# Who adds the mirrored part of a real product: from ScalarE's turned copy to VectorE reading PSUM, with loads, signed copies and taps moved

### Which function is being tuned?

```python
xr = einsum('bchw,oc->bohw', x, reduce_w) + reduce_b
xr = conv3x3_depthwise(xr, dw_w) + dw_b
xr = relu(batch_norm(xr))
fft_feat = fft2(xr, norm='ortho')
attn = softmax(real(qn @ qn.T) * temperature)   # qn: rows of fft_feat, normalised
out = ifft2(attn @ real(fft_feat)).real          # depends on the even part of xr alone
gated = sigmoid(mlp(mean(xr))) * xr
fwm = ifft2(fft_feat * fft2(gated)).real
y = einsum('bchw,oc->bohw', concat([out, fwm]), post_w) + post_b + x
```

### Which lines change?

VectorE adds the mirrored even part straight from the PSUM slot (two instructions, the first column apart); ScalarE's copies `turned` and their semaphore go, and P0 and P1 on TensorE wait for VectorE's add in place of the copy. The residuals of both halves of piece k+2 are asked for after both stores of piece k. The signed copies of D1 for the first three groups are made by ScalarE, the others stay with VectorE. The early taps are 4 after A 6 and none after A 7 (before: 5 and 4), and five taps follow D4 of piece 1, between the low parts of `f` and the adds of E0.

```diff
--- before.py
+++ after.py
@@ -24,9 +24,10 @@
 CONV_ROWS = 16
 NCONV = S // CONV_ROWS
 CONV_OPS = len(TAPS) * 2
-CONV_EARLY = {("D2", 0): 4, ("D2", 1): 4, ("D2", 2): 2, ("D2", 3): 3, ("D2", 4): 3, ("D2", 5): 2, ("D2", 6): 2, ("D2", 7): 2, ("A", 6): 5, ("A", 7): 4}
+CONV_EARLY = {("D2", 0): 4, ("D2", 1): 4, ("D2", 2): 2, ("D2", 3): 3, ("D2", 4): 3, ("D2", 5): 2, ("D2", 6): 2, ("D2", 7): 2, ("A", 6): 4}
 POST_TAPS = {"E1": 1, "D4": 1, "P0": 1, "P1": 1}
 ROW_TAPS = 4
+MIRROR_ACT = 3
 LEAD_TAPS = {3: 3, 4: 3, 5: 3, 6: 3, 7: 3}
 MIDDLE = NCONV - 1
 LOWEST = sum(t // 3 < 2 for t in TAPS) * 2
@@ -115,7 +116,9 @@
 def post_taps(u):
 
     kind, i = u
-    return 0 if i == 0 and kind in ("E0", "E1") or kind == "D4" and i < 2 else POST_TAPS.get(kind, 0)
+    if u == ("D4", 1):
+        return 5
+    return 0 if i == 0 and kind in ("E0", "E1", "D4") else POST_TAPS.get(kind, 0)
 
 
 def conv_before(p):
@@ -223,7 +226,6 @@
         sq = half_sq[:].rearrange("p a b -> p (a b)")[:, 0:1024]
         im = sb("im", [P, CH])
 
-        turned = sb("turned", [P, 2, 2, CH // 2])
         attn = sb("attn", [P, CT, P])
         rdiag = sb("rdiag", [P, CT, P])
         cscale = rdiag
@@ -302,7 +304,6 @@
         w_high = sem("w_high")
         f_high = sem("f_high")
         even_mm = sem("even_mm")
-        even_out = sem("even_out")
         even_in = sem("even_in")
         small = sem("small")
         nrm_ready = sem("nrm_ready")
@@ -485,11 +486,10 @@
                         for dst, src in halves(out, b, k, half, xs[:, k % 2]):
                             sp.dma_start(dst, src).then_inc(stored[half][k % 2], 16)
 
-                        n = 2 * k + half - 1
-                        if n >= 0 and n // 2 + 2 < NCH:
-                            kb, hb = n // 2, n % 2
-                            sp.wait_ge(stored[hb][kb % 2], stored_count(kb, b))
-                            load_res(b, kb + 2, hb)
+                        if half and k + 2 < NCH:
+                            for h in range(2):
+                                sp.wait_ge(stored[h][k % 2], stored_count(k, b))
+                                load_res(b, k + 2, h)
                 for k in range(2):
 
                     for half in range(2):
@@ -626,7 +626,7 @@
                 def post_conv(i, half):
                     k = slot((f"P{half}", i), last)
                     wait_emptied(pe, ("D4", i), b, last)
-                    pe.wait_ge(even_out, 2 * i + half + 1 + 2 * NCH * b)
+                    pe.wait_ge(even_in, 2 * i + half + 1 + 2 * NCH * b)
                     for m in range(2):
                         dst, part = pslot[:, k, CH * m:CH * (m + 1)], slice(P * (2 * half + m), P * (2 * half + m + 1))
                         for t in range(CT):
@@ -821,16 +821,6 @@
                                 a = nc.scalar.activation(gexp[:, t:t + 1], psmall[:, 1 + t:2 + t], ACT.Exp,
                                                          scale=-1.0, bias=ng_b2[:, t:t + 1])
                             a.then_inc(gexp_ready, 1)
-                        if kind in ("E0", "E1"):
-                            half, n = int(kind[1]), 3 if i == 0 else 4
-                            act.wait_ge(even_mm, 2 * i + half + 1 + 2 * NCH * b)
-                            if i >= 1:
-                                act.wait_ge(even_in, 2 * i + half - 1 + 2 * NCH * b)
-                            src = pslot[:, slot((f"P{half}", i), last), :].rearrange("p (m h w) -> p m h w", m=2, w=S)
-                            dst = turned[:, half].rearrange("p m (h w) -> p m h w", w=S)
-                            nc.scalar.activation(dst[:, :, 0:n, 1:S], src[:, :, 3:(3 - n if n < 4 else None):-1, S - 1:0:-1], ACT.Copy)
-                            nc.scalar.activation(dst[:, :, 0:n, 0], src[:, :, 3:(3 - n if n < 4 else None):-1, 0],
-                                                 ACT.Copy).then_inc(even_out, 1)
                         continue
                     k = slot(u, last)
                     if kind == "T1":
@@ -854,6 +844,10 @@
                         spec = pslot[:, k, :].rearrange("p (a m c) -> p m a c", a=2, m=2)
                         nc.scalar.activation(staged[:, n % NST].rearrange("p (m a c) -> p m a c", m=2, a=2), spec,
                                              ACT.Copy).then_inc(rows_staged, 1)
+                        if i < MIRROR_ACT:
+                            mirror = half_sq[:, i % 2, :].rearrange("p (m c) -> p m c", m=3)
+                            nc.scalar.activation(mirror[:, 0:2, :], spec[:, 1, :, :], ACT.Copy,
+                                                 scale=sign[:, 0:1]).then_inc(emptied[k], 1)
                         if i == 1:
                             relu(MIDDLE, CONV_OPS * NCONV * b)
                         if i in (2, 3):
@@ -1055,9 +1049,13 @@
 
                     n = 3 if i == 0 else 4
                     dve.wait_ge(res_full[half][i % 2], res_count(i, b))
-                    dve.wait_ge(even_out, 2 * i + half + 1 + 2 * NCH * b)
-                    own = xs[:, i % 2, 2 * half:2 * half + 2, CH // 2:CH // 2 + S * n]
-                    nc.vector.tensor_tensor(own, own, turned[:, half, :, 0:S * n], ALU.add).then_inc(even_in, 1)
+                    dve.wait_ge(even_mm, 2 * i + half + 1 + 2 * NCH * b)
+                    src = pslot[:, slot((f"P{half}", i), last), :].rearrange("p (m h w) -> p m h w", m=2, w=S)
+                    dst = xs[:, i % 2, 2 * half:2 * half + 2, CH // 2:CH].rearrange("p m (h w) -> p m h w", w=S)
+                    rows = slice(3, 3 - n if n < 4 else None, -1)
+                    nc.vector.tensor_tensor(dst[:, :, 0:n, 0], src[:, :, rows, 0], dst[:, :, 0:n, 0], ALU.add)
+                    nc.vector.tensor_tensor(dst[:, :, 0:n, 1:S], src[:, :, rows, S - 1:0:-1], dst[:, :, 0:n, 1:S],
+                                            ALU.add).then_inc(even_in, 1)
 
                 for u in (order_last if last else order):
                     kind, i = u
@@ -1094,10 +1092,13 @@
                             step(nc.vector.tensor_reduce(tot[:], sums[:], AX_X, ALU.add), "tot")
                             step(nc.vector.tensor_reduce(tsq[:], ssq[:], AX_X, ALU.add), "tsq")
                     elif kind == "D1":
-                        dve.wait_ge(rows_staged, i + 1 + NG * b)
+                        if i >= MIRROR_ACT:
+                            dve.wait_ge(rows_staged, i + 1 + NG * b)
                         spec = pslot[:, k, :].rearrange("p (a m c) -> p m a c", a=2, m=2)
                         mirror = half_sq[:, i % 2, :].rearrange("p (m c) -> p m c", m=3)
-                        if row_group(i) < NG - 1:
+                        if i < MIRROR_ACT:
+                            pass
+                        elif row_group(i) < NG - 1:
                             nc.vector.tensor_scalar(mirror[:, 0:2, :], spec[:, 1, :, :], sign[:, 0:1], None,
                                                     ALU.mult).then_inc(emptied[k], 1)
                         else:
```

### Where does the old version spend its time?

How to read it: one execution, slowest core, us unless ns; L and a number is a source line. 1 busy time by engine, 2 the same in 40 slices (tenths; PEclk the granted TensorE clock), 3 DMA queues, 4 the chain that set the end, 5 groups by cost and what they waited for, 6 DMA issues and landing times. The chain is left out here.

```text
span 3580.5 us, 45779 instructions
## 1 busy us (share of the span) xinstructions
PE 3167.7 (88%) x17184; PEld 2331.5 (65%) x17184; DVE 2802.9 (78%) x3721; ACT 1919.2 (54%) x3091; POOL 1.3 (0%) x8
## 2 busy tenths in 40 slices
PE   5598998989989899898989989899898998989979
PEld 4457576675766758577575766758667586675838
DVE  6789777787878878777797877977778787788844
ACT  4555645556464563645546465564655646456352
POOL 0000000000000000000000000000000000000000
PEclk9799999999999999999999999999999999999999
DMA  4356666566665665656566565656656656565566
GB/s 143 99 164 220 188 194 200 166 208 195 197 195 174 208 201 183 212 166 211 171 208 198 182 206 169 212 186 192 201 174 203 201 186 205 175 202 193 183 188 200
DMA packets 539354, 676.37 MB, mean 189 GB/s; under 512 B 46944, under 2 KB 440320, under 8 KB 539136
## 3 DMA queue, kind: packets, MB, share of 16 engines
q1 hardware_dynamic: 539136, 673.46, 59.6%
HBM read 404.90 MB, written 268.44 MB: 188 GB/s over the span
## 5 line engine op out<-in xcount | busy, mean ns | idle before, releaser
L968 DVE SCALAR_TENSOR_TENSOR xr<-padded,dw_sb,xr 128x1024 f32<-128x1024 f32 x1024 | 1272.0, 1279 | 1.5
L831 ACT ACTIVATE turned<-pslot 128x504 f32<-128x504 f32 (+1 forms) x256 | 148.0, 578 | 653.0 <-PE pslot L525 653.0
L955 DVE TENSOR_TENSOR fxl<-xs,fxh 128x1024 fp32r<-128x1024 f32 x256 | 306.3, 1221 | 212.4 <-ACT fxh L744 212.3
L744 ACT ACTIVATE fxh<-xs 128x1024 fp32r<-128x1024 f32 x256 | 267.9, 1058 | 355.8 <-PE pslot L525 354.4
L525 PE MATMUL pslot<-fxh,wrh 128*128 128x512 f32 x1024 | 419.5, 410 | 40.7 <-DVE fxl L955 40.4
L525 PE MATMUL pslot<-eh,wah 128*128 128x256 f32 (+1 forms) x1152 | 344.0, 299 | 107.1 <-DVE xs L1194 66.0
L525 PE MATMUL pslot<-fxh,pwh 128*128 128x512 f32 x1024 | 426.0, 416 | 0.0
L1194 DVE SCALAR_TENSOR_TENSOR xs<-pslot,po_b,xs 128x512 f32<-128x512 f32 x512 | 359.9, 745 | 70.3 <-PE pslot L525 70.3
L525 PE MATMUL pslot<-fxl,pwh 128*128 128x512 f32 x1024 | 414.7, 405 | 0.0
L525 PE MATMUL pslot<-fxh,pwl 128*128 128x512 f32 x1024 | 413.7, 404 | 0.0
L525 PE MATMUL pslot<-fxl,wrh 128*128 128x512 f32 x1024 | 404.9, 395 | 0.0
(11 more groups left out here) (104 smaller groups left out, 5018.1 us busy)
## 6 DMA issues: line engine op xcount, KB each, us to landing
xs<-in_x SPq DMA_DIRECT2D x128, 1024.0 KB, 6.1
xs<-in_x SPq DMA_DIRECT2D x480, 256.0 KB, 4.1
out_y<-xs SPq DMA_DIRECT2D x480, 256.0 KB, 2.8
rows_to_columns<-staged SPq DMA_DIRECT2D x256, 256.0 KB, 3.8
cols<-rows_to_columns SPq DMA_DIRECT2D x128, 512.0 KB, 3.8
columns_to_rows<-staged SPq DMA_DIRECT2D x128, 512.0 KB, 3.0
pix<-columns_to_rows SPq DMA_DIRECT2D x128, 512.0 KB, 4.9
xs<-in_x SPq DMA_DIRECT2D x32, 192.0 KB, 4.9
```

The lines of the kernel that those rows point to most:

```text
L744: nc.scalar.activation(fxh[:, tiles, :], xs[:, k % 2, tiles, :], ACT.Copy).then_inc(x_high, 1)
L831: nc.scalar.activation(dst[:, :, 0:n, 1:S], src[:, :, 3:(3 - n if n < 4 else None):-1, S - 1:0:-1], ACT.Copy)
L955: nc.vector.tensor_tensor(fxl[:, tiles, :], xs[:, k % 2, tiles, :], fxh[:, tiles, :].bitcast(F32), ALU.subtract).then_inc(x_low, 1)
L968: nc.vector.scalar_tensor_tensor(out=conv_out(t, j), in0=conv_view(t, j, tap), scalar=dw_sb[:, t, tap:tap + 1], in1=conv_out(t, j), op0=AL ...
```

### How long did it take before?

| quantity | before |
|---|---|
| time, median of 3 runs | 3584.88 us (3583.17 to 3585.1) |
| profiled execution, own time | 3582.66 us |
| its span | 3580.5 us |
| mean granted TensorE clock | 0.956 |
| TensorE busy | 3167.7 us (88%) |
| VectorE busy | 2802.9 us (78%) |
| ScalarE busy | 1919.2 us (54%) |
| L831 `turned` copies, ScalarE | 148.0 us in 256 |
| L1060 adds of `turned`, VectorE | 171.0 us in 256, 155.0 us idle before them |
| L968 taps, VectorE | 1272.0 us in 1024, 1279 ns each |
| L1194 adds out of PSUM, VectorE | 359.9 us in 512, 745 ns each |
| L674 (T1), TensorE | 158.2 us idle before it, 86.8 of it released by VectorE L1101 |

### What was predicted before the run?

TensorE, busy for 88% of the span, was taken as the bound, so its waits count. Terms of 4.2 and 0.9 us slower and 0.7 us faster gave 4.4 us in 15 images, 66 us: 3645 us, range 3600 to 3675.

### What happened to the run time?

The kernel now needs 2.7% more time.

The changed kernel takes 3682.01 us (3678.88 to 3686.35, four runs) against 3584.53 us: ratio 1.0271, 95% interval 1.0258 to 1.0284. It is 97.5 us slower. The forecast was 3645 us, 3600 to 3675: the right way, and 7 us outside its range.

A forecast was written before the change was run, and what follows sets the result against it.

The forecast's parts named there:

- Piece 7: Last piece: P0 waits for VectorE's add behind first sums and a tap, 4.2 us of idle TensorE per image.
- the lower clock: After P0's wait at the last piece: about 1 us more, as after the 2.74 us idle time at piece 0.
- T1 and D1: After the last piece: T1 shifts by 5.5 us, less waiting for VectorE's signed copies returns part; 4.2 us slower per image.
- Piece 0: First piece: the 2.74 us wait for low parts goes, five taps delay the add; 0.9 us slower per image.
- Residual loads: Pieces: the residuals' waits of 55.4 us go, only the longer ones held up pieces; 0.7 us faster per image.
- The longer add elsewhere: Away from the first and last pieces: the longer add, estimated at 0.85 us, fits VectorE's idle time.

### Why the direction was right and the size too small

**The main cause.** The direct add moved the release of P0 and P1 from ScalarE's copy, made as soon as E was done, to an instruction in VectorE's queue. In 15 images P0 then waited 4.02 us at piece 7, behind the first sums of the next image and a tap, and 4.90 us at piece 0, behind five taps: 133.9 us of waits in all. Putting ScalarE's copies back, with everything else as changed, took 152.6 us off (3682.0 to 3529.4 us). Keeping the direct add and only moving sums and taps behind it took 136.0 us off (3546.0 us). So the order was what cost: of the 153 us, 17 remain with the direct add, and at piece 0 the first add out of PSUM still comes 1.5 us later per image there, behind the moved taps. The direct add alone in the kernel before, where no taps stand ahead of it at piece 0, cost 56.0 us; beside the other three parts it cost 152.6 us, and those three parts alone made the kernel before 55.7 us faster.

**Piece 7: right on the wait, too small on the clock.** The forecast said that P0 would wait 4.2 us there, and 4.02 were measured. With the direct add alone in the kernel before, this place alone made it 56.0 us slower. The about 1 us foreseen for the lower clock was too little: P0 and P1, 5.6 us before, took 8.0 us in one image and 7.2 in the next (1918.01 to 1926.04, and 2140.98 to 2148.20). Of this the last add out of PSUM saw little: its stretch grew by 3.92 us.

**T1 and D1: the step that failed.** The forecast counted 4.2 us slower per image for piece 7, T1 and D1 together: the next T1 5.5 us later, less what T1 no longer waits for VectorE's signed copies. It gave a price of nothing to the clock behind a later wait of T1, and that is the term that failed. Up to T1 of group 6 the count nearly held, by luck in its parts. The first T1 came 6.6 us later in one image and 5.8 in the next, and not 5.5. From there to T1 of group 6 it took 21.7 us in place of 24.0, as the wait of 4.74 us and the fallen clock at group 3 were gone: 2.3 us back and not 1.3. So T1 of group 6 began 35.8 us after the last add out of PSUM of piece 6 (1911.89 to 1947.72), and 35.0 us in the next image, against 31.6 us before. But it had waited 2.73 us in place of 1.38, since ScalarE, with the ReLU and the signed copies, was now late: its copy of D1 of group 3 to `staged` began 4.4 us after the product was done, against 1.3 us before. Behind that wait TensorE fell to 1.2 GHz: the stretch from the signed copy of group 3 to `rdiag` took 14.3 us in one image and 17.3 in the next in place of 13.0. Piece 7, T1 and D1 cost 6.3 us (3.92 - 0.21 + 2.61), and the 2.1 us over the count are 32 us in 15 images, nearly all of the 37 us that the forecast lacked. With the signed copies back on VectorE the wait was 1.37 us, the stretch 12.99 us in every image, and the kernel 41.6 us faster than changed.

ScalarE's timeline after shows that chain:

```profile
1934.11 0.73 ACT L849 ACTIVATE half_sq<-pslot,sign 128x512 f32<-128x512 f32 x1
1934.68 1.28 ACT L764 ACTIVATE xr<-xr,bn_b,bn_s 128x1024 f32<-128x1024 f32 x1
...
1937.13 1.07 ACT L828 ACTIVATE pix<-pslot 128x1024 f32<-128x1024 f32 x1
1938.04 2.05 ACT L744 ACTIVATE fxh<-xs 128x1024 fp32r<-128x1024 f32 x2
1939.93 1.07 ACT L845 ACTIVATE staged<-pslot 128x1024 f32<-128x1024 f32 x1
1940.83 0.74 ACT L849 ACTIVATE half_sq<-pslot,sign 128x512 f32<-128x512 f32 x1
...
1944.70 1.01 ACT L845 ACTIVATE staged<-pslot 128x1024 f32<-128x1024 f32 x1
```

The ReLU (L764) follows the signed copy with no idle time; before, it stood idle for 1.74 us waiting for the taps. Eight transposes of T1 took 1.09 us at the full clock and 1.97 us behind that wait. The Trainium skill, "TensorE: Matmul & The Clock Gate", section "What's actually happening", has just these two levels, 1.2 and 2.4 GHz, set by how busy the engine has been; the trace agrees, with 0.43 us from one matmul of 512 columns to the next after P0's wait and 0.23 elsewhere.

**Piece 0: right in the sum, blind in the parts.** The old wait of 2.74 us for the low parts was to go, and P0 was to start later behind the five taps, 0.9 us in all. The stretch up to the first add out of PSUM grew by 0.69 us. But this small net held two large terms: the low parts began 3.2 us sooner (71.9 us after the fix of `Z`, 75.1 before), and the add came 3.9 us later behind them (14.65 against 10.73 us). With the five taps behind the adds, the kernel was 82.8 us faster than changed. A sum against the kernel before cannot tell what a part costs. About 0.5 us of the sooner start was luck: a wait of 2.4 us in the transform over columns was followed by a fallen clock, at a cost of 1.6 us, in 12 of 15 images before and in 8 of 15 after, and the forecast had nothing on it.

**Residual loads: too hopeful.** VectorE's 55.4 us of waits for them went, as foreseen, but the pieces gained 0.25 us per image and not 0.7, about 7 us in all. With ScalarE's copies back the same stretch took 71.65 us against 72.33 before: the 0.7 us were there, and the direct add took 0.4 of them.

**The longer add elsewhere: nearly right.** It was to fit VectorE's idle time, and in pieces 1 to 6 TensorE never waits for it; the 0.4 us per image just named is what it cost up to the first sums. VectorE's timeline after, one such piece:

```profile
1880.51 0.16 DVE L1056 TENSOR_TENSOR xs<-pslot,xs 128x8 f32<-128x8 f32 x1
1880.58 0.67 DVE L1057 TENSOR_TENSOR xs<-pslot,xs 128x504 f32<-128x504 f32 x1
...
1884.26 1.41 DVE L1181 SCALAR_TENSOR_TENSOR fxl<-pslot,gate,fxh 128x512 fp32r<-128x512 f32 x2 [1.07 <-ACT fxh L908]
```

VectorE still stands idle for 1.07 us before the low parts.

### What carries over to other kernels?

When a release moves from one engine to another, read what stands ahead of the new releaser in that engine's program order, in the first and the last round of a loop above all: here six pieces in eight showed nothing, and the two at the ends cost 134 us of waits. Work that nobody waits for goes behind the releaser; moving sums and taps there was worth 136 us, with the same instructions. Price a fallen clock behind every TensorE wait that the change makes longer, and give it a range: here the same wait of 2.7 us cost from nothing to over 4 us beside the wait, and a wait of 1.4 us, harmless before, was followed by a fallen clock in some images of another run.

### What did the runs show of the hardware?

The changed kernel's images, from the first low parts of one to those of the next, took 223.9 and 226.7 us in turn through nearly the whole run, with the same waits: after the same wait of 2.73 us the gram products behind T1 took 2.54 us in one image and 3.65 in the next, and the transform after them 1.09 and 1.98 us. In the image that follows the longer spell the clock falls again behind the 2.4 us wait of the transform over columns, and in the other it does not. The length of the slow spell hangs on more than the wait before it.

Whether the clock falls at all does so too. In the kernel before, D1 waited 1.4 us for an add out of PSUM in each of 15 images, without a fall. With ScalarE's copies put back, the same wait at the same place was followed by a fallen clock in 4 of 15 images (eight matmuls of the transform took 1.99 us in place of 1.09):

```profile
1628.47 1.09 PE L676 MATMUL pslot<-ident,xr 128*128 128x128 f32 x8 [0.50 <-DVE xs L1203]
1630.99 1.99 PE L570 MATMUL pslot<-pix,dft 64*64 64x512 f32 x8 [1.42 <-DVE xs L1203]
1632.90 1.80 PE L676 MATMUL pslot<-ident,xr 128*128 128x128 f32 x8
```

In the changed kernel a wait of 1.8 us was never followed by one.

The add that reads PSUM backwards, 504 elements per partition, took 0.672 us, no longer than the 0.690 us of the old one with 512 elements from SBUF; its first column, eight elements, took 0.167 us more, and as the two overlap, the pair came to 0.75 us. The Trainium skill, "VectorE: DVE Perf Modes", section "The TRN2 errata", puts an fp32 add of N elements at (N + 151) / 0.96 ns; by that rule 512 elements take 0.691 us, and an estimate for 504 is 0.682 us. The trace agrees for SBUF, and the add out of PSUM was 0.01 us shorter than the estimate.
